# Routed experts: weights streamed from DRAM for every tile in place of weights resident in SBUF, and the first product computed already turned

### What does this kernel compute?

```python
# 16 sequences of 256 tokens, width 256; E = 8 experts, TOPK = 2, FFN = 512; all float32
x = x + cross_attention(layernorm(x), ctx)
# second layer on layernorm(x): rmsnorm, qkv, rope, causal attention, then per token
h = _rmsnorm(x, ln2_w).reshape(-1, 256)            # T = 4096 tokens
rprobs = softmax(h @ gate_w.T)
topw, topi = top_k(rprobs, 2)
topw = topw / sum(topw)
wfull = zeros((T, E)).at[arange(T)[:, None], topi].set(topw)
for e in range(E):
    w1, w3 = w13[e, :512], w13[e, 512:]
    g = silu(h @ w1.T) * (h @ w3.T)
    out = out + (g @ w2[e].T) * wfull[:, e:e + 1]
return x + out
```

### What does the change do?

The loads of all weights in `route` and the two resident tensors are gone. In `experts` the sync engine reads the tile's expert number into a register and, for each of the 71 tiles, loads that expert's `w13` (1 MB) and `w2` (0.5 MB) from DRAM into rings of three and four buffers; neighbouring tiles of one expert load it again. The loads of tile j+3 are issued after tile j's up product (`w13`) and after tile j-1's down product (`w2`). The first products now hold 128x128 blocks of `w13` and stream the 128 turned tokens (16 matmuls with 128 columns), so that g comes out already turned: its four transposes and the ScalarE copy behind them are gone. PSUM tiles of the turned tokens, gate and up are doubled.

```diff
--- before.py
+++ after.py
@@ -1391,17 +1391,8 @@
                 link(v.reciprocal(const["meta"][:, :, 0, 1], den[:]))
                 link(tt(const["meta"][:, :, 1, 1], ex[:], const["meta"][:, :, 0, 1], ALU.mult))
 
-            @block.sync
-            def _(sp):
-                for e in range(0, E // 2):
-                    sp.dma_start(const["w13"][:, e], dram["w13"][e].rearrange("(c p) o -> p c o", p=P)).then_inc(const["w_experts_in"], 16)
-                    sp.dma_start(const["w2"][:, e], dram["w2"][e].rearrange("(c p) o -> p c o", p=P)).then_inc(const["w_experts_in"], 16)
-
             @block.scalar
             def _(act):
-                for e in range(E // 2, E):
-                    act.dma_start(const["w13"][:, e], dram["w13"][e].rearrange("(c p) o -> p c o", p=P)).then_inc(const["w_experts_in"], 16)
-                    act.dma_start(const["w2"][:, e], dram["w2"][e].rearrange("(c p) o -> p c o", p=P)).then_inc(const["w_experts_in"], 16)
                 act.wait_ge(diffed, 1)
                 nc.scalar.activation(ex[:], diff[:], ACT.Exp).then_inc(exped, 1)
 
@@ -1438,7 +1429,9 @@
 def experts(nc, dram, const):
 
     AHEAD = 4
-    METAS, XS = 2 * AHEAD, AHEAD + 1
+    TABLES = AHEAD + 2
+    METAS, XS = 2 * TABLES, AHEAD + 1
+    WS = 3
     with ExitStack() as ctx:
         def sb(name, shape):
             return ctx.enter_context(nc.sbuf_tensor(f"p8_{name}", shape, F32))
@@ -1446,20 +1439,21 @@
         banks = Banks(const)
 
         sems = Sems(nc, ctx, "p8")
-        w13, w2 = const["w13"], const["w2"]
+        w13 = [sb(f"w13_{s}", [P, DC, 2 * FF]) for s in range(WS)]
+        w2 = [sb(f"w2_{s}", [P, FC, D]) for s in range(WS + 1)]
         meta = [sb(f"meta{s}", [P, 2]) for s in range(METAS)]
         x = [sb(f"x{s}", [P, D]) for s in range(XS)]
         xT = [sb(f"xT{s}", [P, DC, P]) for s in range(2)]
-        sg = [sb(f"sg{s}", [P, FF]) for s in range(2)]
-        g = [sb(f"g{s}", [P, FF]) for s in range(2)]
+        sg = [sb(f"sg{s}", [P, FC, P]) for s in range(2)]
         gT = [sb(f"gT{s}", [P, FC, P]) for s in range(2)]
         y = [sb(f"y{s}", [P, D]) for s in range(2)]
-        px, pg, pu, pgT = banks.take([P, DC, P]), banks.take([P, FF]), banks.take([P, FF]), banks.take([P, FC, P])
-        py = [banks.take([P, D]) for s in range(2)]
+        px, py = ([banks.take(shape) for s in range(2)] for shape in ([P, DC, P], [P, D]))
+        pg, pu = ([banks.take([P, FC, P]) for s in range(2)] for n in range(2))
         meta_in, x_in = sems.some("meta_in", METAS), sems.some("x_in", XS)
-        (x_turned, xT_out, gate_done, up_done, silu_out, g_out, g_turned, gT_out, down_done, y_out, y_added, copied) = (
-            sems.one(n) for n in ("x_turned", "xT_out", "gate_done", "up_done", "silu_out", "g_out", "g_turned", "gT_out",
-                                  "down_done", "y_out", "y_added", "copied"))
+        w13_in, w2_in = sems.some("w13_in", WS), sems.some("w2_in", WS + 1)
+        (x_turned, xT_out, gate_done, up_done, silu_out, gT_out, down_done, y_out, y_added, copied) = (
+            sems.one(n) for n in ("x_turned", "xT_out", "gate_done", "up_done", "silu_out", "gT_out", "down_done", "y_out", "y_added",
+                                  "copied"))
         slots = dram["slots"].rearrange("(j p) c -> j p c", p=P)
 
         def token(j):
@@ -1468,10 +1462,33 @@
         with nc.Block() as block:
             @block.sync
             def _(sp):
-                for j in range(TILES):
+                def table(j):
                     if j >= METAS:
                         sp.wait_ge(y_added, 16 * (j - METAS + 1))
                     sp.dma_start(meta[j % METAS][:], slots[j]).then_inc(meta_in[j % METAS], 16)
+
+                def weights(j):
+                    e = sp.value_load(const["expert"][0:1, j:j + 1], min_val=0, max_val=E - 1)
+                    if j >= WS:
+                        sp.wait_ge(up_done, j - WS + 1)
+                    sp.dma_start(w13[j % WS][:], dram["w13"][bass.ds(e, 1)].rearrange("e (c p) o -> p (e c) o", p=P)).then_inc(
+                        w13_in[j % WS], 16)
+                    if j > WS:
+                        sp.wait_ge(down_done, j - WS)
+                    sp.dma_start(w2[j % (WS + 1)][:], dram["w2"][bass.ds(e, 1)].rearrange("e (c p) o -> p (e c) o", p=P)).then_inc(
+                        w2_in[j % (WS + 1)], 16)
+
+                for j in range(AHEAD):
+                    table(j)
+                for j in range(WS):
+                    weights(j)
+                for j in range(AHEAD, TABLES):
+                    table(j)
+                for j in range(TILES):
+                    if j + WS < TILES:
+                        weights(j + WS)
+                    if j + TABLES < TILES:
+                        table(j + TABLES)
                 sp.wait_ge(y_added, 16 * TILES)
                 parts = 4
                 rows = TOKENS // parts
@@ -1512,90 +1529,68 @@
                     dve.wait_ge(up_done, j + 1)
                     dve.wait_ge(silu_out, j + 1)
                     if j >= 2:
-                        dve.wait_ge(g_turned, j - 1)
-                    nc.vector.tensor_tensor(g[s][:], pu[:], sg[s][:], ALU.mult).then_inc(g_out, 1)
+                        dve.wait_ge(down_done, j - 1)
+                    nc.vector.tensor_tensor(gT[s][:], pu[s][:], sg[s][:], ALU.mult).then_inc(gT_out, 1)
                     if j:
                         out(j - 1)
                 out(TILES - 1)
 
             @block.scalar
             def _(act):
-                def gT_copy(j):
-                    act.wait_ge(g_turned, j + 1)
-                    if j >= 2:
-                        act.wait_ge(down_done, j - 1)
-                    nc.scalar.copy(gT[j % 2][:], pgT[:]).then_inc(gT_out, 1)
-
                 def xT_copy(j):
                     act.wait_ge(x_turned, j + 1)
                     if j >= 2:
                         act.wait_ge(up_done, j - 1)
-                    nc.scalar.copy(xT[j % 2][:], px[:]).then_inc(xT_out, 1)
+                    nc.scalar.copy(xT[j % 2][:], px[j % 2][:]).then_inc(xT_out, 1)
 
                 xT_copy(0)
                 for j in range(TILES):
-                    if j:
-                        gT_copy(j - 1)
                     act.wait_ge(gate_done, j + 1)
                     if j >= 2:
-                        act.wait_ge(g_out, j - 1)
-                    nc.scalar.activation(sg[j % 2][:], pg[:], ACT.Silu).then_inc(silu_out, 1)
+                        act.wait_ge(gT_out, j - 1)
+                    nc.scalar.activation(sg[j % 2][:], pg[j % 2][:], ACT.Silu).then_inc(silu_out, 1)
                     if j < TILES - 1:
                         xT_copy(j + 1)
-                gT_copy(TILES - 1)
 
             @block.tensor
             def _(pe):
                 def turn_x(j):
                     pe.wait_ge(x_in[j % XS], 16 * (j // XS + 1))
-                    if j:
-                        pe.wait_ge(xT_out, j)
+                    if j >= 2:
+                        pe.wait_ge(xT_out, j - 1)
                     for c in range(DC):
-                        mm = nc.tensor.transpose(px[:, c, :], x[j % XS][:, c * P:(c + 1) * P], const["ident"][:])
+                        mm = nc.tensor.transpose(px[j % 2][:, c, :], x[j % XS][:, c * P:(c + 1) * P], const["ident"][:])
                     mm.then_inc(x_turned, 1)
 
-                def turn_g(j):
-                    pe.wait_ge(g_out, j + 1)
-                    if j:
-                        pe.wait_ge(gT_out, j)
-                    for f in range(FC):
-                        mm = nc.tensor.transpose(pgT[:, f, :], g[j % 2][:, f * P:(f + 1) * P], const["ident"][:])
-                    mm.then_inc(g_turned, 1)
-
-                def expert_of(j):
-                    return pe.value_load(const["expert"][0:1, j:j + 1], min_val=0, max_val=E - 1)
-
                 def up(j):
-                    e = expert_of(j)
                     pe.wait_ge(xT_out, j + 1)
-                    if j:
-                        pe.wait_ge(g_out, j)
-                    for out, half, done in ((pg, 0, gate_done), (pu, 1, up_done)):
-                        for c in range(DC):
-                            mm = nc.tensor.matmul(out[:], xT[j % 2][:, c, :], w13[:, e, c, half * FF:(half + 1) * FF],
-                                                  start=(c == 0), stop=(c == DC - 1))
+                    pe.wait_ge(w13_in[j % WS], 16 * (j // WS + 1))
+                    if j >= 2:
+                        pe.wait_ge(gT_out, j - 1)
+                    for out, half, done in ((pg[j % 2], 0, gate_done), (pu[j % 2], 1, up_done)):
+                        for f in range(FC):
+                            at0 = half * FF + f * P
+                            for c in range(DC):
+                                mm = nc.tensor.matmul(out[:, f, :], w13[j % WS][:, c, at0:at0 + P], xT[j % 2][:, c, :],
```

(14 more changed lines are left out.)

### What did one profiled run look like?

The page is one execution under the profiler, slowest core; times in us unless marked ns, Lnnn a source line. Parts: engine busy times, 40 slices in busy tenths (PEclk is TensorE's granted clock), DMA queues, the critical chain, the costliest instruction groups (busy, mean ns, idle before and its releaser), DMA issues. The chain is left out here.

```text
span 1341.8 us, 23160 instructions
## 1 busy us (share of the span) xinstructions
PE 1090.1 (81%) x7358; PEld 723.6 (54%) x7358; DVE 635.0 (47%) x2068; ACT 527.9 (39%) x1144; POOL 543.8 (41%) x817
## 2 busy tenths in 40 slices
PE   2799999998457799999999820019999999999992
PEld 2566666664244567677666610005666666666661
DVE  5688888883235778888885250001221221122110
ACT  1256666666221466666665400002222222222220
POOL 4211111100152456766655417743444444444441
PEclk9999999998577899999999755559999999999997
DMA  3998888780234645655642174002222222223324
GB/s 109 148 137 137 136 137 136 105 113 19 84 72 78 104 74 117 112 112 102 94 87 50 48 267 126 1 20 32 48 44 44 48 48 45 44 47 48 47 38 140
DMA packets 99868, 113.98 MB, mean 85 GB/s; under 512 B 25665, under 2 KB 76936, under 8 KB 99688
## 3 DMA queue, kind: packets, MB, share of 16 engines
q1 hardware_dynamic: 80512, 87.19, 35.9%
q0 software_dynamic: 15680, 18.69, 8.5%
q10 hardware_dynamic: 3560, 6.63, 1.5%
HBM read 45.07 MB, written 26.48 MB: 53 GB/s over the span
## 5 line engine op out<-in xcount | busy, mean ns | idle before, releaser
L1575 PE MATMUL psum<-experts_w,p_xT 128*128 x568 | 258.0, 597 | 0.8 <-ACT p_xT L1533 0.5
L1516 DVE TENSOR_TENSOR p_g<-psum,p_sg 128x512 f32<-128x512 f32 x71 | 49.1, 691 | 343.9 <-PE psum L1575 343.9
L1499 POOL DMA_INDIRECT acc<-p_y,p_meta x71 | 111.6, 1572 | 217.9 <-DVE p_y L1508 205.4
L290 DVE TENSOR_REDUCE s_mx<-psum 128x2 f32<-128x512 f32 x256 | 163.3, 684 | 43.3 <-PE psum L449 42.5
L383 ACT ACTIVATE s_w<-psum 128x512 f32<-128x512 f32 x256 | 138.9, 596 | 64.7 <-PE psum L462 63.8
L1575 PEld LDWEIGHTS psum<-experts_w,p_xT 128*128 128x128 f32 x568 | 103.3, 192 | 104.7 <-issue 104.7
L781 POOL TENSOR_SCALAR_AFFINE_SELECT s_w<-s_w 128x256 f32<-128x256 f32 x256 | 101.4, 413 | 114.2 <-ACT s_w L1017 112.9
L1017 ACT ACTIVATE s_w<-psum 128x384 f32<-128x384 f32 x256 | 112.9, 489 | 70.0 <-PE psum L1136 68.9
L1585 PE MATMUL psum<-experts_w,p_gT 128*128 x568 | 134.4, 380 | 0.8 <-ACT p_gT L1527 0.8
L873 DVE CUSTOM_DVE_ANT_0 s_masked_scores<-psum,mask 128x256 f32<-128x256 f32 x256 | 106.9, 418 | 36.0 <-PE psum L1123 35.8
L1554 PE MATMUL psum<-ident,p_x 128*128 128x128 f32 x142 | 27.4, 275 | 108.5 <-DMA p_x<-h,p_meta 108.5
(11 more groups left out here) (191 smaller groups left out, 2338.2 us busy)
## 6 DMA issues: line engine op xcount, KB each, us to landing
s_qs<-s_qh SPq DMA_DIRECT2D x128, 128.0 KB, 4.9
s_x<-in_x SPq DMA_DIRECT2D x32, 256.0 KB, 4.2
s_qs<-s_ql SPq DMA_DIRECT2D x64, 128.0 KB, 4.6
s_ks<-s_kh SPq DMA_DIRECT2D x64, 128.0 KB, 6.5
s_c<-in_ctx SPq DMA_DIRECT2D x16, 256.0 KB, 5.4
s_ks<-s_kl SPq DMA_DIRECT2D x32, 128.0 KB, 7.4
q1o<-s_o SPq DMA_DIRECT2D x16, 256.0 KB, 4.4
s_a<-q1o SPq DMA_DIRECT2D x16, 256.0 KB, 2.8
```

Of the source, the lines that this page charges most:

```text
L290: nc.vector.tensor_reduce(mx[u % 2][:, :, col(h)], ps0[n % SCORES][:].rearrange("p (c k) -> p c k", k=S), AX.X, ALU.max).then_inc(score_us ...
L1499: nc.gpsimd.indirect_dma_start(dram["acc"], token(j), y[j % 2][:], None, bounds_check=TOKENS + P - 1, compute_op=ALU.add).then_inc(y_added ...
L1575: mm = nc.tensor.matmul(out[:], xT[j % 2][:, c, :], w13[:, e, c, half * FF:(half + 1) * FF], start=(c == 0), stop=(c == DC - 1))
```

### How long did it take before?

| what | value |
|---|---|
| median of 3 runs | 1350.16 us (1345.3 to 1358.18) |
| the profiled execution, its own time | 1343.57 us |
| its span in the profile | 1341.8 us |
| TensorE busy over the span | 1090.1 us (81%) |
| stretch 900 to 1320 us: TensorE busy | 416.81 us of 420 |
| stretch 900 to 1320 us: granted clock | 0.99 |
| stretch 900 to 1320 us: share of the 16 DMA engines | 0.28, 45 GB/s |
| stretch 880 to 900 us: TensorE busy | 0.12 us |
| stretch 1320 to 1342 us (copy to the output): DMA | 0.63, 197 GB/s |

### What was predicted before the run?

The DMA engines were to become the limit at 5.8 us a tile, with the scatter chain bringing the tile to about 6.3 us: 71 x 0.5 = +35 us, plus 3 us for the first tile, predicting 1388 us, range 1332 to 1450.

### Faster or slower?

Run time went up by 4.7%.

| | before | after |
|---|---|---|
| median | 1348.99 us (4 runs, 1345.3 to 1358.18) | 1415.41 us (4 runs, 1402.97 to 1421.92) |
| ratio to before | | 1.0471, interval 1.038 to 1.0561 |
| span of the profiled execution | 1341.8 us | 1411.8 us |
| first scatter, last scatter | 915.7, 1321.4 us | 920.0, 1392.1 us |
| so for one tile (70 intervals) | 5.80 us | 6.74 us |

The kernel is 4.7% slower. The span grew by 70.0 us, and the 70 intervals between scatters hold 66.4 of them: (1392.1 - 920.0) - (1321.4 - 915.7). The first scatter came 4.3 us later, and the tail behind the last one was 0.7 us shorter.

The account below looks back on a forecast made before the run.

Parts of the forecast that it names:

- TensorE's side: In the experts' stage, TensorE, never idle before at 5.83 us a tile, would allow about 5.4 to 5.6 us.
- the saving from the four transposes of g: On TensorE, removing these transposes, 0.60 us with their tail, saves about 0.45 us of pitch a tile.
- a possible cost of more weight loads: On TensorE, sixteen short matmuls replace four long ones; loading their weights costs 0 to 0.3 us a tile.
- The DMA engines as the limit: In the experts' stage, 4.1 us for weights and 1.7 us of today's traffic make 5.8 us a tile, cancelling TensorE's gain.
- The chain of scatters: Between tiles' scatters, 2.0 us slack; landing stretches from 3.8 to 5 to 6.5 us, restart 0.8: about 6.3 us a tile.
- The faster outcome that was named: In the experts' stage, transfers overlap, the chain keeps its slack, TensorE sets 5.5 us a tile: 1327 us; chance of faster 0.18.
- Routing and the first tile: Load removed from routing was off the path; the first tile's weights now load after dispatch, beside the gathers: +3 us.
- Clock: TensorE will wait some of the time, so its granted clock, 1.00 before, may fall; held by the range's upper end.

### Why was the prediction right in its direction and too mild in its size?

**The main cause.** Every scatter into the accumulator waits until the one before has landed, and a landing takes 5.9 us instead of 3.8 us once 1.57 MB of weights per tile share the 16 DMA engines. With about 0.86 us from a landing to the next scatter, a tile takes 6.74 us instead of 5.80 us, 70 x 0.94 = 66 us in all, and TensorE's own gain of 0.3 us a tile never shows. With alternate tiles scattered into two accumulators, so that two scatters may be under way, and every weight still loaded for every tile, the kernel took 1321.43 us against 1342.36 us of the kernel before in the same session; the changed kernel took 1415.41 us, measured beside 1348.99 us. The landings stayed long, 6.5 us, with the two accumulators. With the traffic taken away instead (new computation, weights resident) the kernel took 1324.58 us, and with the traffic but the old computation 1404.11 us. So the loss needs both, the wait in the chain and the traffic that makes it long; the traffic's volume alone costs nothing here.

**TensorE's side: right.** The prediction took the saving from the four transposes of g, set against a possible cost of more weight loads, and came to 5.4 to 5.6 us a tile. With the new computation on resident weights the tile took 5.50 us, and that kernel took 1324.58 us. The four transposes of g took 0.44 us of TensorE's time from their start to the next product's start in the trace before, as the prediction said, though the row it names shows only their 0.60 us. It priced a short matmul at 0.12 us from a row of eight instructions with 8 columns each in 1.06 us; by plain division that row gives 0.13. A tile's first products before, in 8 instructions, and in the changed kernel, in 32 with 128 columns each, are

```profile
1065.96 3.60 PE L1575 MATMUL psum<-experts_w,p_xT 128*128 x8
```

```profile
1058.31 3.73 PE L1574 MATMUL psum<-p_xT,p_w 128*128 128x128 f32 x32
```

which is 3.73 / 32 = 0.117 us for each short instruction, and 0.13 us more for the tile, inside the 0 to 0.3 us forecast. The 24 more weight loads of 0.19 us each, 4.6 us in the records, are thus hidden nearly whole behind the matmuls. 0.44 less 0.13 is the step from 5.82 to 5.52 us a tile.

**The DMA engines as the limit: the step that was wrong.** The prediction added 4.1 us of engine time for the weights to 1.7 us of the traffic there was, got 5.8 us and called the engines the limit instead of TensorE. With two accumulators and all weights still streamed, the share of the DMA engines was 1.04 at 5.52 us a tile, which is 5.7 us of engine time, close to the sum. But that is more than the tile is long, so transfers overlap in this share, and adding shares doesn't tell when the engines are full. TensorE was busy for 280.00 of 280 us in that kernel, so the stream held nobody up. A transfer of weights took 7.7 us to land there, longer than a tile, and cost nothing, since the stream runs up to three tiles ahead. In the changed kernel the engines, at a share of 0.90 and 273 GB/s against 332, had room left. The forecast time escaped this error, as the prediction priced the chain still higher, and took the chain's figure.

**The chain of scatters: right mechanism, too small a term.** The prediction read 2.0 us between a landing and the next scatter from the trace before and called all of it slack; a restart takes 0.86 us, as measured in the changed kernel, so only 1.2 us was. It expected landings of 5 to 6.5 us and 0.8 us to restart, and summed this to about 6.3 us a tile and +35 us. Restart was 0.86 us. The landing's median was 5.9 us, inside the range given, but the sum had used about 5.5, below the middle of that range and without a reason. The 0.4 us of landing and 0.05 us of restart that were missing, paid 70 times without slack, are the 31 us between the forecast's +35 and the measured +66. On this point the Trainium skill, "DMA: Bandwidth & Descriptors", section "Queues, rings and completion order", says that each DMA engine takes turns between its queues a whole packet at a time. The scatter's landing agrees: 3.8 us without the stream, 4.4 with two thirds of the weights' bytes for each tile (`w2` loaded for the first four tiles only) and 6.0 with all of them. No run here shows the turns themselves, and a gather took 5.1 us to land with two thirds as with all, so the landing doesn't follow the bytes alone.

**The faster outcome that was named.** The prediction said that if transfers overlapped better than their shares add up and the chain kept its slack, TensorE would set 5.5 us a tile and the time would be 1327 us, 23 us under the kernel before. The first condition held, the second didn't. With the chain opened by a second accumulator the time was 1321 us, 21 us under the kernel before in its session.

**Routing and the first tile: right.** The load taken out of routing gave nothing, as the first tables of the experts' stage were issued at 894.38 us before and at 896.06 us after. From there to the first transpose it was 5.50 us (899.88) and became 9.09 us (905.15), 3.6 us for 3 forecast. This cost of the start comes once.

**Clock.** The granted clock in the stretch of the tiles was 0.97 with TensorE idle for 13% of it, and 0.99 before. It is a mean of two levels: TensorE was idle for 3.2 us up to 974.3 us, and the granted clock, 1.00 until then (2.4 GHz), read 0.50 (1.2 GHz) from 976 to 978 us and 1.00 again from 980 us. The prediction named such a fall as possible. Since the scatters set the pace and TensorE waited for them, this isn't where the time went.

### What carries over to other kernels?

When background traffic is added, ask first which serial chain of small transfers runs through the same DMA engines, and price it as landing plus restart, times its number of links. It costs nothing while that sum stays under the pace of everything else: here 5.52 - 0.86 = 4.7 us was left for a landing, which 3.8 and 4.4 us kept and 5.9 us didn't. Spare bandwidth doesn't protect such a chain, and a deep prefetch protects only the stream. If the chain can't be dropped, two destinations with a count each take it off the path; here that took 1.8% off the kernel before (1.0 to 2.5% by the interval), but setting the second accumulator up and adding it in at the end was left out, and its cost isn't measured. An estimate: the copy of one accumulator to the output ran from 1395.8 to 1411.8 us in the changed kernel, 16 us, so reading a second one there may take a large part of the 21 us gained. The wait itself can't simply go, since every token goes to two experts and two tiles may add to the same row: the Trainium skill, "DMA: Bandwidth & Descriptors", section "Rules for kernel authors", has an accumulating transfer beside another write of the same bytes lose one of them, and asks to wait for the earlier one; no run here tried it.

### What did the runs show of the hardware that was not expected?

- 332 GB/s of mixed traffic, scatters with accumulation and gathers of 1 KB rows among it, ran for 280 us beside a TensorE that was busy the whole time at a granted clock of 1.00. The share of the DMA engines read 1.04, so a share near 1 isn't proof by itself that DMA is what the kernel waits for.
- From 1000 to 1200 us a gather's median landing went from 2.9 us to 5.1 us and a scatter's from 3.8 to 6.0 us under the stream. Single scatters took from 3.6 to 9.2 us over the whole run, where they took 3.5 to 4.0 us before. A chain without slack pays the mean of this spread: 5.85 us of landing and 0.86 us of restart are 6.71 of the 6.74 us a tile.
